# Another order of the first setup program of a graph-network kernel

### What is the reference?

```python
h_t = log_map_zero(h_hyper)              # arctanh(t) * x / t, t = 0.1 * |x|
for r in range(R):
    xr = jnp.where((etype == r)[:, None], h_t[src], 0.0)
    msg_t = msg_t + jnp.einsum('ei,hio->eho', xr, rel_weight[r])
diff = mobius_add(h_hyper[src], -h_hyper[dst])     # needs x.x, x.y per node
score = leaky_relu(jnp.einsum('ed,ehd->eh', log_map_zero(diff), attn_vec[etype]))
alpha = softmax of score over the edges of one destination
...
# the layers after it
x = _layernorm(x + layer(x, src, dst, ...), axis=-1)
```

### Which lines change?

VectorE's list is put in another order: the remainders of weights and features, the attention vectors' parts and the copies of the turned features come ahead of the packing of the edge rows and of the counts; the norms come ahead of the use of the counts. The one large comparison becomes eight, one for each column. Twelve of fifteen counts are sums by sign on ScalarE instead of nine. The scaled copy of the features moves from GpSimd to ScalarE, and ScalarE's second weight part comes ahead of its sums.

```diff
-    BY_SIGN = 9
+    BY_SIGN = 12
...
@@ gpsimd
-            pool.wait_ge(x_loaded, 32)
-            pool.tensor_scalar(g.node[:, :, 0:D], g.x[:], -2 * C, None, ALU.mult)
             pool.wait_ge(m1_ready, 1)
             pool.tensor_copy(g.wp[0:D, 2], g.wp[0:D, 0]).then_inc(low_ready, 1)
...
@@ scalar
             act.copy(xs[:, :, 3], g.x[:])
+            act.activation(g.node[:, :, 0:D], g.x[:], ACT.Copy, scale=-2 * C)
             act.wait_ge(rest_ready, 1)
             act.copy(xs[:, :, 1], rest[:]).then_inc(x2_ready, 1)
+            act.wait_ge(w_rest, 1)
+            act.copy(g.wp[:, 1], w32[:]).then_inc(m2_ready, 1)
             act.wait_ge(rest2_ready, 1)
             act.copy(xs[:, :, 2], rest[:]).then_inc(xs_ready, 1)
-
             act.wait_ge(starts_ready, 1)
             for c in range(BY_SIGN):
                 a(act.activation(junk[:], start1[0:CI, :], ACT.Sign, bias=beside[:, c:c + 1], scale=-1.0, accum_out=signs[:, c:c + 1]))
             act.sem_inc(signed, 1)
-            act.wait_ge(w_rest, 1)
-            act.copy(g.wp[:, 1], w32[:]).then_inc(m2_ready, 1)
             act.wait_ge(w_rest2, 1)
...
@@ vector
-            dve.tensor_tensor(below1[:], lastf[:].unsqueeze(2).to_broadcast([LR, 8, WT]),
-                              edge1[0:LR, :].unsqueeze(1).to_broadcast([LR, 8, WT]), ALU.is_lt).then_inc(compared, 1)
+            for c in range(8):
+                m = dve.tensor_scalar(below1[:, c, :], edge1[0:LR, :], lastf[:, c:c + 1], None, ALU.is_gt)
+            m.then_inc(compared, 1)
             dve.tensor_tensor(below0[:], lastf[:, 1::2].unsqueeze(2).to_broadcast([LR, 4, NT - 1]),
                               edge0[0:LR, :].unsqueeze(1).to_broadcast([LR, 4, NT - 1]), ALU.is_lt).then_inc(compared, 1)
+
+            dve.wait_ge(m1_ready, 1)
+            dve.tensor_tensor(w32[:], w32[:], g.wp[:, 0], ALU.subtract).then_inc(w_rest, 1)
+            dve.wait_ge(x1_ready, 1)
+            dve.tensor_tensor(rest[:], g.x[:], xs[:, :, 0], ALU.subtract).then_inc(rest_ready, 1)
+            v(dve.tensor_scalar(start1[:], edge1[:], 1.0 / WIN, None, ALU.mult))
+            v(dve.tensor_scalar(start0[:], edge0[:], 1.0 / P, None, ALU.mult))
+            dve.wait_ge(summed, 2)
+            dve.tensor_tensor(start1[:], start1[:], starts1[:, 0:WT], ALU.add).then_inc(starts_ready, 1)
+            v(dve.tensor_tensor(start0[:], start0[:], starts0[:, 0:NT - 1], ALU.add))
+            dve.wait_ge(x2_ready, 1)
+            dve.tensor_tensor(rest[:], rest[:], xs[:, :, 1], ALU.subtract).then_inc(rest2_ready, 1)
+
+            dve.wait_ge(m2_ready, 1)
+            dve.tensor_tensor(w32[:], w32[:], g.wp[:, 1], ALU.subtract).then_inc(w_rest2, 1)
+
+            dve.wait_ge(av_loaded, 32)
+            v(dve.tensor_copy(av_parts[:, 0], avT[:]))
...
+            dve.sem_inc(av_ready, 1)
+
+            for n, q in enumerate(groups):
+                k = min(4, NT - q)
+                dve.wait_ge(turn, n + 1)
+                dve.tensor_copy(g.xT[:, q:q + k], pst[n % 2][:, 0:k]).then_inc(turned, 1)
 
             v(dve.tensor_scalar(e_bits[:], e_src[:], P - 1, None, ALU.bitwise_and))
             dve.tensor_copy(f1[:, :, 0, :], e_bits[:].rearrange("p (a n) -> p a n", n=P)).then_inc(parted, 1)
...
-            v(dve.tensor_scalar(start1[:], edge1[:], 1.0 / WIN, None, ALU.mult))
...
             dve.wait_ge(starts_ready, 1)
             for c in range(BY_SIGN, CC):
                 v(dve.tensor_scalar(junk2[:], start1[0:CI, :], number1[:, c:c + 1], 0.0, ALU.is_le, ALU.add, accum_out=signs[:, c:c + 1]))
-
-            dve.wait_ge(m1_ready, 1)
...
+            dve.wait_ge(squared, 1)
+            v(dve.tensor_reduce(n2[:], sq[:], X, ALU.add))
...
+            v(dve.tensor_scalar(g.factor[:], g.factor[:], 10.0, None, ALU.mult))
             dve.wait_ge(signed, 1)
             v(dve.tensor_scalar(g.tile_of1[:, 0:BY_SIGN], signs[:, 0:BY_SIGN], 0.5, 0.5 * WT, ALU.mult, ALU.add))
...
-            dve.wait_ge(m2_ready, 1)
-            dve.tensor_tensor(w32[:], w32[:], g.wp[:, 1], ALU.subtract).then_inc(w_rest2, 1)
-
-            dve.wait_ge(squared, 1)
-            v(dve.tensor_reduce(n2[:], sq[:], X, ALU.add))
...
```

More of the change, by code:

```diff
@@ new lines, in _ @@
+            dve.wait_ge(av_loaded, 32)
+            v(dve.tensor_copy(av_parts[:, 0], avT[:]))
+            v(dve.tensor_tensor(avT[:], avT[:], av_parts[:, 0], ALU.subtract))
+            v(dve.tensor_copy(av_parts[:, 1], avT[:]))
+            v(dve.tensor_tensor(avT[:], avT[:], av_parts[:, 1], ALU.subtract))
+            v(dve.tensor_copy(av_parts[0:D, 2], av_parts[0:D, 0]))
+            v(dve.tensor_copy(av_parts[D:P, 2], avT[D:P]))
+            dve.sem_inc(av_ready, 1)
[3 more added lines that the diff above has]
+                dve.tensor_copy(g.xT[:, q:q + k], pst[n % 2][:, 0:k]).then_inc(turned, 1)
@@ L372, in _ @@
             v(dve.tensor_copy(g.tile_int0[:], g.tile_of0[:]))
[L374 to L377, removed]
+            dve.wait_ge(squared, 1)
+            v(dve.tensor_reduce(n2[:], sq[:], X, ALU.add))
+            v(dve.tensor_scalar(g.node[:, :, SQ:SQ + 1], n2[:].unsqueeze(2), C, None, ALU.mult))
+            atanh_ratio_vector(v, dve, n2[:], t[:], w1[:], w2[:], g.factor[:], n2_ready, norm_ready, ratio_ready, log_ready, 1)
+            v(dve.tensor_tensor(g.factor2[:], g.factor[:], g.factor[:], ALU.mult))
+            v(dve.tensor_scalar(g.factor[:], g.factor[:], 10.0, None, ALU.mult))
             dve.wait_ge(signed, 1)
```

### What does the profiler show before the change?

How to read it: one execution, slowest core, us unless ns; L and a number is a source line. 1 busy time by engine, 2 the same in 40 slices (tenths; PEclk the granted TensorE clock), 3 DMA queues, 4 the chain that set the end, 5 groups by cost and what they waited for, 6 DMA issues and landing times. The chain is left out here.

```text
span 1758.1 us, 32746 instructions
## 1 busy us (share of the span) xinstructions
PE 1297.5 (74%) x9376; PEld 1040.8 (59%) x9376; DVE 1475.5 (84%) x3336; ACT 849.1 (48%) x1686; POOL 1033.0 (59%) x1125
## 2 busy tenths in 40 slices
PE   1456525788777777777778787877777777679997
PEld 0212224666666666666666666666666665259787
DVE  6667845799999999999999999999999997855555
ACT  1777833454555554555554545545555543312651
POOL 3165457777777777777777777777777751000000
PEclk8678865699999999999999999899999998798999
DMA  4265765666666666666666666655666640920000
GB/s 113 24 233 230 303 243 151 176 176 177 177 177 177 174 178 176 177 177 177 175 178 171 177 175 174 170 172 168 177 173 177 177 141 13 375 104 1 2 2 20
DMA packets 88386, 278.64 MB, mean 158 GB/s; under 512 B 26420, under 2 KB 30489, under 8 KB 83408
## 3 DMA queue, kind: packets, MB, share of 16 engines
q0 software_dynamic: 56128, 164.32, 35.2%
q1 hardware_dynamic: 31932, 111.18, 16.6%
q10 hardware_dynamic: 160, 1.05, 0.3%
HBM read 191.49 MB, written 84.99 MB: 157 GB/s over the span
## 5 line engine op out<-in xcount | busy, mean ns | idle before, releaser
L847 POOL DMA_INDIRECT att_ring<-message_table,l_msg_col x856 | 920.3, 1075 | 276.9 <-issue 256.8
L891 PE MATMUL att_part<-att_val,att_oh 128*128 128x265 f32 x1712 | 487.4, 432 | 186.4 <-ACT att_oh L1003 146.8
L956 ACT CAST att_windows<-att_cnt 128x500 f32 x400 | 229.7, 574 | 574.6 <-PE att_cnt L911 568.5
L891 PEld LDWEIGHTS att_part<-att_val,att_oh 128*128 128x128 f32 x1712 | 337.6, 207 | 277.5 <-ACT att_oh L1003 199.6
L879 PE MATMUL att_xd<-l_node,att_ohT 128*128 x1712 | 246.6, 289 | 31.7 <-issue 24.7
L1081 DVE TENSOR_TENSOR att_val<-att_ring,att_ex 128x1056 f32<-128x1056 f32 x210 | 262.3, 1249 | 4.3 <-issue 0.2
L879 PEld LDWEIGHTS att_xd<-l_node,att_ohT 128*128 128x128 f32 x1712 | 219.1, 200 | 40.8 <-issue 40.1
L911 PE MATMUL att_cnt<-att_cell_h,att_lane_h 128*128 128x100 bf16 x1600 | 217.9, 268 | 0.0
L1067 DVE TENSOR_TENSOR g_sums<-g_sums,att_part 128x265 f32 x428 | 181.4, 424 | 32.6 <-PE att_part L891 20.0
L911 PEld LDWEIGHTS att_cnt<-att_cell_h,att_lane_h 128*128 128x128 bf16 x1600 | 143.8, 116 | 33.2 <-issue 7.5
L1003 ACT CAST att_oh<-att_oh 128x512 f32<-128x512 bf16 x214 | 141.3, 661 | 8.2 <-PE att_part L891 8.2
(11 more groups left out here) (357 smaller groups left out, 1795.4 us busy)
## 6 DMA issues: line engine op xcount, KB each, us to landing
matrix<-att_windows SPq DMA_DIRECT2D x80, 525.0 KB
message_table<-tab_row SPq DMA_DIRECT2D x25, 1476.0 KB, 6.4
tail_matrix<-matrix SPq DMA_DIRECT2D x8, 1950.0 KB, 25.0
att_ring<-message_table,l_msg_col POOLq DMA_INDIRECT x856, 3.2
tail_matrix<-matrix SPq DMA_DIRECT2D x2, 1975.0 KB, 29.1
att_brk<-breaks SPq DMA_DIRECT2D x27, 64.5 KB
rows<-prep_f SPq DMA_DIRECT2D x2, 816.0 KB
prep_w<-in_L_gnn_rel_weight ACTq DMA_DIRECT2D x2, 512.0 KB, 6.2
```

What stands on the lines that cost most here:

```text
L847: pool.indirect_dma_start(out=ring[:, t % RING, j, :], out_offset=None, in_=g.msg_dram[:, :], in_offset=bass.IndirectOffsetOnAxis(ap=g.msg ...
L891: m = pe.matmul(part[j][:, 0:OUTC], oh32[:, p % 2, 2 * j + h, :], val[:, p % 2, 2 * j + h, :], start=(h == 0), stop=(h == 1))
L956: act.copy(windows[:, bass.ds(at, BANKW)], cnt[r % 2][:, 0:BANKW]).then_inc(evacuated, 1)
```

### How fast was the old version?

| what | value |
|---|---|
| time, median of 3 runs | 1758.8 us (1751.52 to 1764.68) |
| profiled execution, its time | 1759.93 us |
| its span | 1758.1 us |
| busy share of the span: VectorE, TensorE, GpSimd, ScalarE | 84%, 74%, 59%, 48% |
| VectorE busy from 20 to 35 us, from 35 to 50 us | 14.78 us, 12.88 us |
| ScalarE busy from 20 to 35 us, from 35 to 50 us | 3.32 us, 2.98 us |
| first product of the table program | 73.88 us |

### Did it help?

The kernel needs nearly the same time, 0.49% less.

The changed kernel takes 1751.62 us in the median of 20 runs (1738.34 to 1758.28), against 1758.21 us before (20 runs, 1751.52 to 1772.64). The ratio is 0.9951 with a 95% interval of 0.9931 to 0.997, which is 5.3 to 12.1 us less, 8.6 in the middle. The profiled execution took 1758.28 us, the slowest of its 20; its span is 1756.5 us.

A forecast was written before the change was run, and what follows sets the result against it. Setup's end, set by the last of VectorE, ScalarE and the edge rows' store, was taken to count: near 60 us instead of 73.5, so 1758.8 - 13.8 = 1745 us, with 1738 to 1753 in 8 of 10 cases.

The forecast's parts named there:

- The sum: Whole kernel: setup ends near 60 us instead of 73.5, a gain of 13.8 us, so 1758.8 - 13.8 = 1745 us.
- The chain through VectorE and ScalarE: Setup: third feature part near 32 us, edge rows near 43.5, ScalarE's twelve sums until 45, norms on VectorE near 57.
- The hole that the order fills: Setup before the change: ScalarE idles from 23 to 45 us, and the new order fills this time.
- the store would end last: End of setup: the edge rows' store, issued near 43.5 us instead of 32.85, lands near 59.5 and ends last.
- a copy of 2.2 us: Setup: a GpSimd copy overlaps the eight compares, which therefore need 4.5 to 7 us.
- The way to the other side: Setup and tables: sums and stores hold each other up, TensorE starts colder, time near 1762 us; slower by over 1%: 0.03.

### Why was the prediction right?

**The cause.** The kernel is faster because its setup program ends 13.1 us earlier, at 60.8 us instead of 73.9, and nothing behind it gets shorter: the tables took 180.5 us before and 180.2 after, attention 1145.6 and 1157.0, the stretch behind attention 358.2 and 358.5. Of the 13.1 us, 0.6 come from edges that landed earlier in the execution after, and not from the change. With the new order alone setup ended 8.0 us earlier (65.9 us), with the short comparisons, the move of the scaled copy and the three further sums alone 6.1 us earlier (67.8 us).

**The size.** The forecast was a setup end near 60 us and a time of 1745 us. Setup's end came within 1 us of it. The time came out as 1751.6 us, inside the range of 1738 to 1753 but only 1.4 us from its upper edge; the ratio of 0.9951 stands for 5.3 to 12.1 us, where 13.8 was forecast. So the end of setup was foreseen for the right reasons, and that the time fell inside the range owes something to luck. The sum itself has a slip: from 73.5 to 60 are 13.5 us, and 13.8 comes out only with the ends of 73.3 and 59.5.

**The chain through VectorE and ScalarE was right.** The eight comparisons were given 4.5 to 7 us and took 6.01. The third feature part was expected near 32 us and came at 31.4, the edge rows near 43.5 and came at 43.3, ScalarE's twelve sums were expected until 45 and ended at 44.1, and VectorE's last instruction near 57 ended at 56.4. Two readings on the way were inexact without harm. In the kernel before, the sums by sign did not follow the transposes but ran beside them (from 49.98 and 50.12 us on). And a mean of 948 ns with a read-out of 186 makes 1.13 us for a sum, not 1.07; the two overlap, and 12 sums took 12.8 us, 1.07 each. The hole that the order fills can be read off: ScalarE was busy for 3.32 + 2.98 us between 20 and 50 us before, and for 12.52 + 13.62 us after.

```profile
20.00:35.00 15.00, 8.04 (x45) 4.98 (x46) 13.62 (x19) 12.52 (x13) 0.53 (x1) 0.83 0.00 0
35.00:50.00 15.00, 5.33 (x103) 4.48 (x100) 13.70 (x25) 13.62 (x22) 0.00 (x0) 0.50 0.25 82
```

(Stretches of the kernel after; the fourth busy time is ScalarE's.)

**That the store would end last was right.** The edge rows are stored at 43.4 us instead of 32.9, off the path before and on it now: VectorE is done at 56.4 us and waits until 60.8. From the issue of the store to the next program it was 17.4 us, where 16 were reckoned. With the store of the features, 800 of 2432 KB, moved ahead to 18 us, the next program started at 57.4 us, 1.1 us behind VectorE's last instruction. This is what the new order gave back, 3.4 us.

**Left out of the reasons: what GpSimd cost VectorE.** The prediction put the gain down to the order, and saw GpSimd only in a copy of 2.2 us that overlaps with the comparisons; for that it allowed rightly, as one comparison took 2.25 us beside the copy. In the timeline of the kernel before stands a line of 96 elements that takes 3.34 us beside GpSimd's scaled copy; after, without that copy, the same line takes 0.24 us. A cast of 1024 columns behind it took 2.25 us before and 0.70 after:

```profile
19.00 7.86 POOL L247 TENSOR_SCALAR l_node<-l0t_x 128x1600 f32<-128x1600 f32 x1 [13.28 <-DMA l0t_x<-in_x]
...
22.64 3.34 DVE L329 TENSOR_TENSOR prep_below<-prep_lastf,prep_edge 102x96 bf16<-102x96 f32 x1
...
27.44 2.25 DVE L333 CAST prep_f<-prep_e_bits 102x1024 f32<-102x1024 int32 x1
```

With the scaled copy put back on GpSimd, and all else as after the change, one comparison took 4.64 us instead of 0.62 and setup ended at 63.5 us, which is 2.7 us later, and about 3.5 once the edges' earlier landing in that run is taken off. The Trainium skill says in "SBUF — State Buffer", section "Who interferes with whom", that VectorE and GpSimd share a port pair that whoever comes first holds for its whole instruction, and names instructions with two inputs in SBUF and the fast modes of copies and of operations with a scalar as those that contend. The trace agrees, with 3.34 against 0.24 us for the first and 4.64 against 0.62 us for the second kind; which instructions ran in a fast mode it does not show.

**The step that was missing: attention varies by as much as the whole gain.** The sum took the stages behind setup as fixed. Over eight profiled executions of this kernel and its variants the attention stage, whose code none of them touches, took between 1142.1 and 1157.0 us: 1145.6 us in the kernel before (setup end 73.9), 1157.0 after (60.8), 1150.9 with the order alone (65.9) and also with the features stored first (57.4), 1142.4 with the other parts alone (67.8), 1149.3 with the scaled copy on GpSimd (63.5), 1152.7 and 1142.1 with setup lengthened to 97.7 and 179.3. Among the six with setup ends from 57 to 74 us, the earlier ends have rather the longer attention, which would be a loss that belongs to the change. The medians of the timed runs do not bear that out. From each median take that of the kernel before that was timed beside it, and the shift of setup's end in the profiles. What is left is an estimate of how much longer the stages behind setup took: 6.5 us after the change, 0.1 with the order alone, but 4.4 less with the other parts alone, 3.2 less with the features stored first, and 4.5 and 0.9 less with the two longer setups.

Longer blocks of attention go with a lower granted clock of TensorE. Here are two blocks of 8 steps that follow each other, first in the profile before, then the same two in the profile after:

```profile
462.17:505.97 43.80, 34.67 (x244) 29.34 (x243) 42.21 (x102) 22.30 (x50) 34.05 (x33) 0.96 0.63 180
505.97:550.01 44.04, 35.14 (x248) 29.76 (x248) 43.09 (x105) 22.19 (x51) 34.29 (x33) 0.96 0.61 174
```

```profile
447.96:495.08 47.12, 38.41 (x242) 31.07 (x240) 42.65 (x103) 21.30 (x49) 36.46 (x35) 0.89 0.61 172
495.08:540.05 44.97, 34.55 (x253) 29.32 (x253) 42.62 (x103) 24.29 (x55) 33.59 (x33) 1.00 0.60 173
```

The two last 87.8 us before and 92.1 after. Of the 24 blocks from the third on, 4 have a mean clock of 0.93 or less before and 9 after. Each of the 7 blocks whose clock was lower after than before was longer, by 1.1 to 3.8 us; of the 7 with a higher clock, 5 were shorter. Inside the block of 47.12 us the clock falls to the lower of its two levels, 1.2 GHz, three times, around 450, 457 and 491 us:

```profile
447.96:453.00 5.04, 4.17 (x19) 2.98 (x17) 4.86 (x10) 1.76 (x6) 3.96 (x4) 0.66 0.64 181
456.00:460.00 4.00, 3.91 (x12) 2.97 (x13) 1.93 (x4) 0.00 (x0) 3.09 (x4) 0.57 0.56 148
490.00:494.00 4.00, 3.63 (x10) 2.64 (x11) 3.90 (x9) 0.53 (x2) 3.09 (x4) 0.57 0.76 231
```

TensorE had stood idle for 0.87 us, 1.12 us and 0.59 us there, and then got eight matrix products of weighted sums that took 3.6 to 3.7 us together; at 484.8 us, with the clock at its higher level, the same eight took 2.0. That the clock is the cause of the longer blocks is not shown: the blocks at 1.00 last 45.0 us and are longer than most of those at 0.96, and whatever made TensorE wait may have come first. In the 20 timed runs of the changed kernel the longer ones tend to the lower clock as well: the four executions with a mean granted clock of 0.900 or below took 1754.0 to 1758.0 us, the four with 0.905 or above 1738.3 to 1751.6. The tie is loose, as the longest, of 1758.3 us, had 0.903.

**What becomes of a shift of setup's end is settled.** With setup lengthened by 118.5 us against the changed kernel (105.4 against the kernel before) the time rose to 1.0606 of the kernel before (1.0559 to 1.0654), and one for one would be 1 + 105.4 / 1758.2 = 1.060. By that interval the stages behind setup take back at most 7 us of the 105. An earlier end comes through as well: with the features stored first setup ended 16.5 us before that of the kernel before, and the ratio of 0.9897 (0.9846 to 0.9948) stands for 9 to 27 us. Why the 20 runs gave 5.3 to 12.1 us, and not the 12.5 that are left of 13.1 without the earlier edges, stays open by 0.4 us at the edge of the interval: a draw of attention that was longer than the mean fits, as the profiled execution shows one, but it was not shown that all of it is chance.

**The way to the other side did not come.** It was that the sums and the stores hold each other up and that the tables start with a colder TensorE, so that nothing is gained. The granted clock over the tables' stretch was 0.78 before and after, and its length the same within 0.3 us.

### What carries over to other kernels?

In a program that ends in a barrier, list for each engine and each outgoing store when it ends: a store that is moved back to clear the way for computation can become the last to end, and what needs no computed data can be stored ahead of it. Look for short VectorE instructions whose duration doesn't fit their size, and see what GpSimd runs beside them; moving that work to an idle ScalarE can be worth a good part of a new order (3.5 us here, against 8.0 for the order alone). Where a later stage varies by more than the gain, read the gain from the stage's own boundaries in the trace, and test whether it passes through by a shift that is many times larger.

### What did the runs show of the hardware that was not expected?

- GpSimd's scaled copy of 128x1600 numbers was shown as 7.86 us long beside a VectorE comparison with two inputs, and as 4.30 us where the VectorE comparisons with one input were there; a VectorE instruction of 0.24 us took 3.34 us beside it, and one of 0.62 us took 4.64 us.
- With the order alone, GpSimd's second copy (64x2048) lasted 5.24 us beside two VectorE differences, against 2.35 us in the changed kernel, and a VectorE instruction of 24 columns 1.75 us beside it, against 0.18. Each engine can be the one that is held up.
- The same attention code took 1142 to 1157 us in eight profiled executions; in the longest, 9 of 24 blocks had a mean granted clock of 0.93 or less, against 4 of 24 in one of 1145.6 us.
